# Reciprocal roots of the layer norms: GpSimd's power in place of ScalarE's logarithm and exponential with a refinement on VectorE

**Trace summary.** The page is one execution under the profiler, slowest core; times in us unless marked ns, Lnnn a source line. Parts: engine busy times, 40 slices in busy tenths (PEclk is TensorE's granted clock), DMA queues, the critical chain, the costliest instruction groups (busy, mean ns, idle before and its releaser), DMA issues. The chain is left out here.

```text
span 1226.5 us, 14970 instructions
## 1 busy us (share of the span) xinstructions
PE 877.2 (72%) x4024; PEld 567.5 (46%) x4024; DVE 893.2 (73%) x1871; ACT 637.0 (52%) x977; POOL 758.5 (62%) x618
## 2 busy tenths in 40 slices
PE   4377785864788998778789976557877798634354
PEld 2132331321346665434556653245776687513244
DVE  3488989979977968888888789997736654566611
ACT  1456383462288878457577854243734464413331
POOL 3799889778786667887847687766107610442123
PEclk9687786985888998888789989687978799856578
DMA  8634434336344666644355556232666465100021
GB/s 272 123 104 131 111 98 110 104 95 160 98 130 113 210 185 188 182 112 127 108 154 154 158 162 181 69 102 86 202 188 199 130 175 154 42 24 11 19 62 31
DMA packets 135378, 155.28 MB, mean 127 GB/s; under 512 B 16069, under 2 KB 85822, under 8 KB 135168
## 3 DMA queue, kind: packets, MB, share of 16 engines
q1 hardware_dynamic: 128208, 138.83, 40.8%
q0 software_dynamic: 7088, 15.51, 3.9%
HBM read 134.35 MB, written 23.25 MB: 128 GB/s over the span
## 5 line engine op out<-in xcount | busy, mean ns | idle before, releaser
L559 POOL TENSOR_TENSOR ring<-chan,ring 128x512 f32<-128x512 f32 x256 | 364.3, 1439 | 149.5 <-DVE ring L1151 131.0
L904 PE MATMUL ps<-ring,consts_s 128*128 128x512 f32 x512 | 310.3, 730 | 101.4 <-POOL ring L571 65.9
L696 ACT ACTIVATE ps<-chan,neg_a 128x512 f32<-128x512 f32 x256 | 175.0, 689 | 193.4 <-DVE ring L1151 190.5
L672 ACT ACT_TABLE_LOAD x181 | 232.2, 1283 | 76.7 <-PE ps L927 25.4
L926 PE MATMUL ps<-xgT,w_s 128*112 128x128 f32 x1104 | 209.6, 316 | 63.5 <-DVE act_s L1277 47.2
L904 PEld LDWEIGHTS ps<-ring,consts_s 128*128 128x128 f32 x512 | 106.6, 229 | 242.8 <-issue 176.3
L926 PEld LDWEIGHTS ps<-xgT,w_s 128*112 128x112 f32 x1104 | 172.9, 197 | 89.6 <-DVE act_s L1277 51.5
L1151 DVE TENSOR_TENSOR_SCAN ring<-ps,carry,ring 128x512 f32<-128x512 f32 x128 | 159.8, 1270 | 32.5 <-ACT ps L696 20.4
L1151 DVE TENSOR_TENSOR_SCAN ring<-ps,ring 128x512 f32<-128x512 f32 x128 | 152.2, 1210 | 33.7 <-ACT ps L696 21.1
L571 POOL TENSOR_TENSOR ring<-ring 128x512 f32<-128x512 f32 x128 | 168.6, 1317 | 11.3 <-PE ps L904 11.0
L1162 DVE TENSOR_TENSOR ring<-ring 128x512 f32<-128x512 f32 x128 | 145.9, 1140 | 1.1 <-PE ps L904 1.1
(11 more groups left out here) (243 smaller groups left out, 1174.2 us busy)
## 6 DMA issues: line engine op xcount, KB each, us to landing
ring<-bc_scratch SPq DMA_DIRECT2D x128, 512.0 KB, 5.3
w_s<-in_w SPq DMA_DIRECT2D x92, 336.0 KB, 3.8
w_s<-in_w SPq DMA_DIRECT2D x92, 168.0 KB, 4.5
xg<-token_scratch SPq DMA_DIRECT2D x20, 256.0 KB, 5.8
expert_scratch<-yo SPq DMA_DIRECT2D x20, 256.0 KB, 6.2
dispatch_scratch<-ring POOLq DMA_DIRECT2D x1, 2064.0 KB, 10.2
chan<-dispatch_scratch SPq DMA_DIRECT2D x8, 258.0 KB, 2.9
res<-in_x SPq DMA_DIRECT2D x8, 256.0 KB, 9.0
```

The lines of the kernel that those rows point to most:

```text
L559: G.tensor_tensor(bx[:, g % UR, :], dtu[:, b % 2, h, :], bc[:, m % BCR, 0, :], ALU.mult)\
L672: S.preload_act_table_set(which)
L696: S.activation(dA[:, g % 2, :], dt[:, b % 2, h, :], ACT.Exp, scale=neg_a[:, h, n:n + 1])\
L904: mm(yacc[:, h, :], ident, hc[:, g % UR, :], start=False, stop=(n == N - 1)).then_inc(acc_done, 1)
```

**Timings so far.**

| | before |
|---|---|
| median of 3 runs | 1236.85 us (1231.97 to 1241.28) |
| profiled execution's own time | 1228.53 us |
| its span | 1226.5 us |
| mean granted clock | 0.819 |
| PE busy | 877.2 us (72%) |
| PEld busy | 567.5 us (46%) |
| DVE busy | 893.2 us (73%), 1871 instructions |
| ACT busy | 637.0 us (52%), 977 instructions |
| of it loads of activation tables | 232.2 us, 181 loads of 1283 ns |
| POOL busy | 758.5 us (62%), 618 instructions |

**Reference program.**

```python
def _layernorm(x, axis=-1, eps=1e-05):
    m = jnp.mean(x, axis=axis, keepdims=True)
    v = jnp.var(x, axis=axis, keepdims=True)
    return (x - m) / jnp.sqrt(v + eps)

def reference(...):                     # x is (4, 1024, 128), float32
    x = x + _L0_attn_ref(_layernorm(x, axis=-1), ...)   # layer norm "in"
    x = x + _L0_ffn_ref(_layernorm(x, axis=-1), ...)    # layer norm "ffn"
    x = x + _L1_attn_ref(_layernorm(x, axis=-1), ...)   # layer norm "attn"
    x = x + _L1_ffn_ref(_layernorm(x, axis=-1), ...)    # "moe"
    return x

# _L0_attn_ref: a selective state-space scan (256 channels, 16 states):
    dA = jnp.exp(jnp.einsum('bld,dn->bldn', dt, A))
    h = a_t * h + b_t * u_t[..., None];  y_t = jnp.einsum('bdn,bn->bd', h, c_t)
# _L0_ffn_ref: top 2 of 8 experts, act = a * silu(g), weights by softmax
# _L1_attn_ref: linear attention, decayed cumulative sums of k and k * v
# _L1_ffn_ref: top 1 of 8 experts with capacity; its own layer norm again ("moe_again"):
    def _layer_norm(x, g, b, eps=1e-05):
        mu = x.mean(-1, keepdims=True)
        var = ((x - mu) ** 2).mean(-1, keepdims=True)
        return (x - mu) * jax.lax.rsqrt(var + eps) * g + b
```

**Change tried.** The logarithm and the exponential on ScalarE, the refinement on VectorE (`newton`) and the addition of epsilon on VectorE are taken out. GpSimd adds epsilon and raises to the power of -0.5, in 128x4 tensors, at the step in which ScalarE did its part before; for the second norm of the last layer it makes the whole second root in the same place. VectorE waits for it just before it applies the norm.

```diff
--- before.py
+++ after.py
@@ -176,9 +176,9 @@
         rows = sb("rows", [P, 2, NT, ROW])
 
         LN = ("in", "ffn", "attn", "moe", "moe_again")
-        st, mv, var, r0, rt, rstd = ({n: sb(f"{what}_{n}", [P, NT, *more]) for n in LN}
-                                     for what, more in (("st", [6]), ("mv", [2]), ("var", []), ("r0", []), ("rt", []),
-                                                        ("rstd", [])))
+        st, mv, var, rstd = ({n: sb(f"{what}_{n}", [P, NT, *more]) for n in LN}
+                                     for what, more in (("st", [6]), ("mv", [2]), ("var", []), ("rstd", [])))
+        inv_sqrt = sb("inv_sqrt", [P, NT])
         lg, mx, ixf = ({n: sb(f"{what}_{n}", [P, NT, 8]) for n in ("ffn", "moe")}
                        for what in ("logits", "sorted", "experts"))
         ix = {n: sb(f"indices_{n}", [P, NT, 8], U32) for n in ("ffn", "moe")}
@@ -234,7 +234,8 @@
         act_link = sem("act_link")
         side_filled = [sem(f"side_filled{n}") for n in range(2)]
         side_read = [sem(f"side_read{n}") for n in range(2)]
-        var_ready = {n: sem(f"var_ready_{n}") for n in LN}
+        stats_ready = {n: sem(f"stats_ready_{n}") for n in LN if n != "moe_again"}
+        pool_link = sem("pool_link")
         rstd_ready = {n: sem(f"rstd_ready_{n}") for n in LN}
         xn_ready = {n: sem(f"xn_ready_{n}") for n in LN if n != "moe_again"}
         hist_ready = sem("history_ready")
@@ -513,6 +514,7 @@
             G.memset(ones_f, 1.0).then_inc(consts_made, 1)
             G.memset(cum[:, :, :], 0.0).then_inc(consts_made, 1)
             G.memset(tot_f[:, :, :], 0.0).then_inc(consts_made, 1)
+            G.memset(inv_sqrt[:, :], -0.5).then_inc(consts_made, 1)
             for m in range(MAXT):
                 G.memset(over_at[:, m:m + 1], float(TR * m)).then_inc(consts_made, 1)
 
@@ -543,6 +545,26 @@
                     G.tensor_tensor(bias_f[32 * part + 32:32 * part + 32 + E, :], bias_f[rows_, :], bias_s[rows_, :],
                                     ALU.subtract).then_inc(bias_split, 1)
             pool.wait_ge(bias_split, 10)
+
+            ch = Chain(pool, pool_link)
+
+            def inverse_root(name, variance):
+                ch.link(G.tensor_scalar(var[name][:, :], variance, EPS, None, ALU.add))
+                return G.tensor_tensor(rstd[name][:, :], var[name][:, :], inv_sqrt[:, :], ALU.pow)
+
+            def rstd_of(name, b):
+                if b == 0:
+                    pool.wait_ge(consts_made, 5 + MAXT)
+                pool.wait_ge(stats_ready[name], b + 1)
+                inverse_root(name, mv[name][:, :, 1]).then_inc(rstd_ready[name], 1)
+
+            def rstd_again(b):
+                r1, v2, r2 = rstd["moe"], var["moe_again"], rstd["moe_again"]
+                pool.wait_ge(rstd_ready["moe"], b + 1)
+                ch.link(G.tensor_tensor(v2[:, :], r1[:, :], r1[:, :], ALU.mult))
+                ch.link(G.tensor_tensor(v2[:, :], v2[:, :], mv["moe"][:, :, 1], ALU.mult))
+                ch.link(inverse_root("moe_again", v2[:, :]))
+                G.tensor_tensor(r2[:, :], r2[:, :], r1[:, :], ALU.mult).then_inc(rstd_ready["moe_again"], 1)
 
             def inputs_of_scan(b, n):
                 m = b * N + n
@@ -628,6 +650,12 @@
                             .then_inc(scattered, 16)
 
             for t in range(STEPS):
+                for name, begin, at in (("in", -SCAN0, 1), ("ffn", D_F, 3), ("attn", D_C, 1), ("moe", D_G, 1)):
+                    for b, k in parts_at(t, begin):
+                        if k == at:
+                            rstd_of(name, b)
+                            if name == "moe":
+                                rstd_again(b)
                 for b, k in parts_at(t, -1):
                     if 0 <= k < N:
                         inputs_of_scan(b, k)
@@ -680,12 +708,6 @@
             S.activation(half_bg[:, :], b_gate, ACT.Copy, scale=0.5).then_inc(params_exp, 1)
             act.wait_ge(params_ready, 1)
 
-            def rstd_of(name, b):
-                act.wait_ge(var_ready[name], b + 1)
-                tables(LOG_EXP)
-                ch.link(S.activation(r0[name][:, :], var[name][:, :], ACT.Ln))
-                S.activation(r0[name][:, :], r0[name][:, :], ACT.Exp, scale=-0.5).then_inc(rstd_ready[name], 1)
-
             def decays(b, n, h):
                 g = unit(b, n, h)
                 if g >= 2:
@@ -704,8 +726,6 @@
                 S.activation(carry[:, n, :], hs[:, g % UR:g % UR + 2, H - 1], ACT.Copy).then_inc(carried, 1)
 
             def inputs(b, k):
-                if k == 1:
-                    rstd_of("in", b)
                 if k == 4:
                     if not first_part(b):
                         ch.link(S.activation(nT[:, 0:TAPS - 1], nT[:, H:H + TAPS - 1], ACT.Copy))
@@ -744,8 +764,6 @@
                     S.activation(sz[:, b % 2, h, :], bank, ACT.Silu).then_inc(has_read(f"in.z{h}", b), 1)
 
             def route(b, k):
-                if k == 3:
-                    rstd_of("ffn", b)
                 if k == 6:
                     S.activation(x1nT, filled(act, "ffn.T", b), ACT.Copy).then_inc(has_read("ffn.T", b), 1)
                 if k == 9:
@@ -779,8 +797,6 @@
                     S.activation(sg[:, j % 2, :], gate, ACT.Silu).then_inc(silu_ready, 1)
 
             def attention(b, k):
-                if k == 1:
-                    rstd_of("attn", b)
                 if k == 4:
                     if b >= 2:
                         filled(act, "logits", b - 2)
@@ -808,10 +824,6 @@
                     S.activation(th, bank, ACT.Tanh, bias=half_bg[:, 0:1], scale=0.5).then_inc(has_read("gate", b), 1)
 
             def moe(b, k):
-                if k == 1:
-                    rstd_of("moe", b)
-                if k == 3:
-                    rstd_of("moe_again", b)
                 if k == 5:
                     act.wait_ge(res_scale_ready, b + 1)
                     if b >= 2:
@@ -1103,23 +1115,17 @@
             def wide(column):
                 return column.to_broadcast([P, NT, 8])
 
-            def newton(name, b):
-                dve.wait_ge(rstd_ready[name], b + 1)
-                ch.link(V.tensor_tensor(rt[name][:, :], r0[name][:, :], r0[name][:, :], ALU.mult))
-                ch.link(V.tensor_tensor(rt[name][:, :], rt[name][:, :], var[name][:, :], ALU.mult))
-                ch.link(V.tensor_scalar(rt[name][:, :], rt[name][:, :], -0.5, 1.5, ALU.mult, ALU.add))
-                ch.link(V.tensor_tensor(rstd[name][:, :], r0[name][:, :], rt[name][:, :], ALU.mult))
-
             def norm_stats(name, b):
                 for j in range(NT):
                     last = V.bn_stats(st[name][:, j, :], res[:, b, j, :])
                 ch.link(last)
                 for j in range(NT):
                     last = V.bn_aggr(mv[name][:, j, :], st[name][:, j, :])
-                ch.link(last)
-                V.tensor_scalar(var[name][:, :], mv[name][:, :, 1], EPS, None, ALU.add).then_inc(var_ready[name], 1)
-
-            def norm_apply(name, b, dst, scale):
+                last.then_inc(stats_ready[name], 1)
+
+            def norm_apply(name, b, dst, which=None):
+                dve.wait_ge(rstd_ready[which or name], b + 1)
+                scale = rstd[which or name]
                 for j in range(NT):
                     last = V.tensor_scalar(dst(j), res[:, b, j, :], mv[name][:, j, 0:1], scale[:, j:j + 1],
                                            ALU.subtract, ALU.mult)
@@ -1167,10 +1173,9 @@
                     dve.wait_ge(x_loaded[b], 16)
                     norm_stats("in", b)
                 if k == 2:
-                    newton("in", b)
                     if b:
                         after_read(dve, "in.T", b - 1)
-                    norm_apply("in", b, lambda j: xn_a[:, j, :], rstd["in"])
+                    norm_apply("in", b, lambda j: xn_a[:, j, :])
                     if first_part(b):
                         if b:
                             after_read(dve, "in.z1", b - 1)
@@ -1195,10 +1200,9 @@
                     after_read(dve, "out", b)
                     norm_stats("ffn", b)
                 if k == 4:
-                    newton("ffn", b)
                     if i and first_part(b):
                         dve.wait_ge(xs_scattered[(i - 1) % 2], ((i - 1) // 2 + 1) * PARTS * 2 * NT * 16)
-                    norm_apply("ffn", b, lambda j: xn_f[:, part, j, :], rstd["ffn"])
+                    norm_apply("ffn", b, lambda j: xn_f[:, part, j, :])
                 if k == 8:
                     bank = filled(dve, "route", b)
                     V.tensor_copy(lg["ffn"][:, :, :], bank[:, 0:NT * E].rearrange("p (t e) -> p t e", e=E))\
@@ -1295,10 +1299,9 @@
                 if k == 0:
                     norm_stats("attn", b)
                 if k == 2:
-                    newton("attn", b)
                     if b:
                         after_read(dve, "attn.T", b - 1)
```

(16 more changed lines are left out.)

**Estimate beforehand.** VectorE was taken to set the pace during the scan, then a chain of short steps between engines with none full. From 1236.85 us, minus 27 (VectorE), plus 7 (GpSimd), minus 2 (drain): about 1215 us, range 1190 to 1241.

**Effect.** New time over old: 1.0109, so slower.

With the power on GpSimd the kernel took 1249.36 us (1243.33 to 1251.77), against 1235.48 us (1231.97 to 1241.28) for the kernel before beside it. The ratio is 1.0109, with a 95% interval of 1.0084 to 1.0133: slower by about 1.1%, where the prediction said 1215 us.

What follows compares the result with a forecast made beforehand.

Steps and rivals of the forecast that it cites:

- VectorE's relief: Scan stage: taking 28 small instructions per part from VectorE wins about a third of some 80 us, 25 to 30 us.
- The sum: Whole kernel: 1236.85 - 27 + 7 - 2, about 1215 us, from VectorE, GpSimd and drain terms.
- works a step ahead: Scan stage: GpSimd, idle some 17 us per part, mostly fits 13 new instructions because it runs ahead.
- One reading behind it: Of 101 us busy in VectorE's small-instruction groups, some 80 us were said to lie in the scan stage.
- GpSimd's term: Scan stage: GpSimd's wait for statistics and its new instructions sometimes hold back the scan's inputs, losing 5 to 8 us.
- The drain: After the scan: seven GpSimd links take about the old 3.57 us; ScalarE saves table loads; 0 to 5 us won.
- The named way to the slow side: GpSimd, before scan inputs and gathers: 40 powers at 3 us or more; at 1 us beyond slack each, about 1255 us.

**Why the prediction was wrong.**

The main cause of the slowdown is the start: GpSimd's queue is the wrong place for the first root. The head of that queue waits until 38.67 us for the expert biases, so the first normalisation starts at 47.00 us instead of 17.74 and the first scan at 73.83 us instead of 48.69. (A part is 512 of the tokens. Eight parts follow one another through the kernel, first through the scan and then through the layers behind it; the drain is what is left of the span after the last scan.) With the first root put ahead of that wait, and nothing else changed, the kernel took 1223.21 us instead of 1249.36; with the late start alone put into the kernel before, that took 1258.94 us instead of 1236.42.

The measured times make one account:

| step | us | difference |
|---|---|---|
| the kernel before | 1236.42 | |
| GpSimd makes the roots in place of ScalarE, VectorE still executes its 28 small instructions per part, first root early | 1252.68 | +16.3 |
| VectorE's small instructions out | 1223.21 | -29.5 |
| the first root behind the biases: the change as made | 1249.36 | +26.2 |

The first two steps are measured in this order only: what VectorE's relief is worth while ScalarE still makes the roots, no run shows. The late start was also put into the kernel before, and cost 22.5 us there.

Point by point:

- *The sum had no term for the start.* It added up 27 us won by VectorE's relief, 7 us lost on GpSimd and 2 us won in the drain. For this it looked only at the stage of the scan and at the drain, in averages of 100 us or more, and said that GpSimd "works a step ahead". That holds in the steps, not before them. This is the step that failed, and by itself it turns a gain into a loss: 26.2 us. The trace of the kernel before had the fact, in the list of GpSimd's groups (the last figures are the idle time before it):

```profile
L539 POOL CAST bias_s<-att 8x800 bf16<-8x800 f32 x3 | 3.4, 1137 | 27.3 <-DMA att<-in_b 27.2
```

  The diff had the other half: the root is issued inside the loop of steps, behind those instructions. In the kernel before the wait did little harm, since GpSimd spent it beside the work of the other engines; the change put that work behind it. Nearly all of the late start is kept to the end (22.5 us with the late start alone, where the first scan moved by 25.5): every part follows the one before it at a fixed number of steps.

- *VectorE's relief was sized rightly.* Predicted were 25 to 30 us for 28 instructions per part; putting them back cost 29.5 us. The place was partly wrong: all of it was booked on the scan stage, while the traces give 21.6 us there and 11.8 in the drain. One reading behind it was off: of the 101 us that these instructions are busy, 69 and not 80 lie in the scan stage (up to 848 us, the end of the last scan) and 32 in the drain. So the size came out right partly by luck. The reason that 101 us of busy time are worth only 29.5 was right in kind. Much of that time is waiting for GpSimd, and a neighbour inherits some of it: VectorE's busy time fell by 67.8 us, while the application of the "ffn" norm rose from 8.9 to 25.9 us. The waiting is seen in the kernel before, where a 128x4 instruction of VectorE, 0.17 us when alone, starts beside GpSimd's multiplication and ends with it:

```profile
151.25 1.26 POOL L571 TENSOR_TENSOR ring<-ring 128x512 f32<-128x512 f32 x1
151.34 1.19 DVE L1110 TENSOR_SCALAR rt_ffn<-rt_ffn 128x4 f32<-128x4 f32 x1
152.47 1.26 POOL L559 TENSOR_TENSOR ring<-chan,ring 128x512 f32<-128x512 f32 x1
152.57 1.18 DVE L1111 TENSOR_TENSOR rstd_ffn<-r_ffn,rt_ffn 128x4 f32<-128x4 f32 x1
```

  The Trainium skill, page "SBUF — State Buffer", section "SBUF: two separate sides", says that VectorE and GpSimd share one pair of ports under an exclusive lock, which one instruction holds to its end; on VectorE's side it names instructions in a mode that uses both ports, or with two inputs in SBUF. These rows agree: 1.19 us instead of 0.17, ending at 152.53 where GpSimd's ends at 152.51, and the same at 153.75 for the instruction with two inputs. So do the scans, which read one of their tensors from PSUM: beside GpSimd or not, all 256 took 1.19 to 1.28 us. GpSimd's power does not agree; its rows are in the last section.

- *GpSimd's term was too small.* Predicted were 5 to 8 us of harm; the move to GpSimd cost 16.3 us, net of what it spared ScalarE. The busy time was in range: the 13 instructions of a part took 8.0 us (4 to 13 were assumed), though one power, at 1.04 us, lay just above the 0.3 to 1. What was wrong is that GpSimd's idle time would hide nearly all of it. With every power executed twice, about 43 us more of GpSimd's time cost 29.4 us. A little over half of that fell into the scan stage (16.9 us by the traces, for 20 powers): some 17 us of GpSimd's idle time per 100 are not slack when VectorE's scan waits in the same step for GpSimd's product, and these waits grew from 40.3 to 60.7 us. The rest fell into the drain (15.1 us for the other 20), where the engines wait for one another in a chain.

- *The drain came out as predicted, near zero.* From the last scan to the end it took 381.1 us instead of 379.9. The small sum hides two larger terms: with the roots on GpSimd and VectorE's small instructions kept it took 392.8 us, so the move cost 12.9 us there and the relief gave 11.8 back. In the last part's last norm, which took 3.57 us from the addition of epsilon to the use of the root over 17 links, seven links on GpSimd take 3.72 us (1169.50 to 1173.22):

```profile
1169.50 0.23 POOL L552 TENSOR_SCALAR var_moe<-mv_moe 128x4 f32<-128x4 f32 x1 [13.04 <-DVE mv_moe L1123]
1169.81 1.04 POOL L553 TENSOR_TENSOR rstd_moe<-var_moe,inv_sqrt 128x4 f32<-128x4 f32 x1
...
1170.92 0.20 POOL L564 TENSOR_TENSOR var_moe_again<-rstd_moe 128x4 f32<-128x4 f32 x1
...
1171.80 1.04 POOL L553 TENSOR_TENSOR rstd_moe_again<-var_moe_again,inv_sqrt 128x4 f32<-128x4 f32 x1
...
1172.91 0.20 POOL L567 TENSOR_TENSOR rstd_moe_again<-rstd_moe_again,rstd_moe 128x4 f32<-128x4 f32 x1
1173.22 1.11 DVE L1130 TENSOR_SCALAR rows<-res,mv_moe,rstd_moe_again 128x128 f32<-128x128 f32 x4 [2.08 <-POOL rstd_moe_again L567]
```

- *The named way to the slow side was not the one that came.* It was a power that costs several us; it costs 1.04. The forecast time on that side, 1255 us, was near the measured 1249.36 by luck, for another reason.

What stays open: how the 16.3 us split into GpSimd's cost and ScalarE's relief. No run has both the old roots on ScalarE and idle powers on GpSimd. Nor do the traces place them: between the two profiled executions lie 24.3 us, since that of the kernel before was 8 us faster than its median.

**What to carry to other kernels.**

When work moves to another engine's queue, look at what stands ahead of its first instance, not only at the steady steps: here a wait for a load that only later stages need held up the first root, and with it the whole pipeline, by 25 us. Pull the first instance ahead of such set-up, which made a kernel that was 1.1% slower into one that is 1.0% faster. And count an engine's idle time as slack only if no other engine waits for it in the same step: 43 us put into GpSimd's queue, which was idle a third of the span, cost 29.4 us. In a drain, where short steps follow one another from engine to engine, there is hardly any such slack: half of that loss arose there.

**What the hardware showed that was not expected.**

- A power on GpSimd takes 1.04 us for 128x4 elements, where a multiplication of the same size takes 0.20 us and an addition of a constant 0.23 us. A whole multiplication of 128x512 takes 1.27 us (the median of the scan's products).
- The power is nearly constant: over its 40 executions in the kernel after it took 1.036 us at least, and the medians of its five groups lie between 1.036 and 1.044 us. Only three took over 1.1 us (1.33, 1.33 and 1.48), and each of them began while VectorE was executing an instruction with two inputs in SBUF.
- The power does not hold up VectorE as the large multiplication does. VectorE's instructions that begin while it runs keep their undisturbed times, also those with two inputs in SBUF, such as the last line of each pair here (a 128x512 multiplication in 0.67 us, where the fastest of the 128 took 0.656):

```profile
250.29 1.04 POOL L553 TENSOR_TENSOR rstd_ffn<-var_ffn,inv_sqrt 128x4 f32<-128x4 f32 x1
250.91 0.67 DVE L1168 TENSOR_TENSOR ring<-ring 128x512 f32<-128x512 f32 x1
...
1049.19 1.04 POOL L553 TENSOR_TENSOR rstd_attn<-var_attn,inv_sqrt 128x4 f32<-128x4 f32 x1
...
1049.49 0.19 DVE L1382 TENSOR_TENSOR rk<-rk,d 128x32 f32<-128x32 f32 x1
```

  With every power executed twice VectorE was busy 825.0 us against 824.5. So a lock that GpSimd's instruction holds from its first to its last moment is not what these rows show for the power. Why, no run tells.
